# A three-part decoder layer on eight cores: waits carried by instructions, waits left out that others imply, and a rounding constant in bf16

## The chip, the cores and the metric

The kernel runs on all eight cores of one Trainium2 chip, one program for all of them. The metric is device time in microseconds (us) of the slowest core. TensorE is called PE here and its weight loads PEld, VectorE is DVE, ScalarE is ACT, GpSimd is POOL, and SP is the engine that issues the DMAs. Before the change the median of three runs is 505.67 us (505.32 to 507.29).

## The reference, cut to what matters

```python
x = _layernorm(x + attn(x))          # self attention: 16 heads of 16, a time bias, sigmoid gate, scores over the 128 rows
x = _layernorm(x + xattn(x, ctx))    # cross attention against ctx_1024, 16 heads of 16, output bias
x = _layernorm(x + ffn(x))           # silu(gate) * up, 256 -> 704 -> 256, fp4 grid on inputs and weights

def fp4_quant_dequant(x):            # for the inputs and the weights of all three products of the ffn
    xb = blocks of 16 along the last dim
    scale = max(max(|xb|) / 6, 1e-12)
    q = nearest value of (0, .5, 1, 1.5, 2, 3, 4, 6), with sign, of xb / scale
    return q * scale
```

x and ctx_1024 are 128 x 128 x 256, everything is float32. The self attention works on one entry of the first axis at a time (a tile of 128 rows), and its result, ordered by head ahead of entry, is reshaped to 128 x 128 x 256 before its output product. A tile of the later parts therefore needs results of all the tiles of the core before it.

## The kernel before, in words

Each core has 16 tiles of 128 rows by 256. There are two stages.

In the first stage (loop over `i`, 17 rounds) tile `i` goes through self attention: PE projects queries and keys from x split in two f16 parts, makes a first pass of the scores (`pass_one`, L311), DVE takes their maxima (`maxima`, L951, two reductions of 128x1024, one for each pair of head groups), ACT seeds the scores with the bias (L615), PE adds the exact products and the shift (L321, L328), ACT takes the exponentials (L590), PE multiplies with v (L345) and turns the result (L351), DVE divides (L957, L963), and SP writes it to a DRAM tensor `ctx_dram`. In the first 12 rounds DVE and POOL also bring one of 12 pieces of the ffn weights to the fp4 grid: `scale_blocks` (L908 to L913), `rounding_constants` (L917, L918), the addition of the constant (L1022), and on POOL its subtraction (L818). The constant is a power of two times 1.5 * 2^22; adding and subtracting it rounds. After that DVE makes the low halves of the next tile's queries and keys (`low_heads_a`, L927 and L932).

In the second stage (loop over `r`, 20 steps) five jobs run on five different tiles in each step, with the names `o` (output projection of the self attention and the first norm), `sc` (queries and scores of the cross attention), `cx` (its values and the second norm), `ga` (gate and up products) and `dn` (the down product and the third norm). The order of the work on each engine is that of the code; nothing reorders it. What orders the engines against each other is semaphores alone: every engine has its own list of instructions, `then_inc` raises a semaphore at an instruction's end, and `wait_ge` holds the engine's list until the semaphore has the count. In the kernel before, every `wait_ge` is an instruction of its own that stands ahead of the one that needs it. The helper `at_least` is such a wait where the count is above zero. Most of the second kind guard a buffer that is written again. The ring of `dve_step` and `pool_step` (`mark`, `ready`, `link`) is a wait of an engine on its own earlier instruction, wherever one reads what the one before wrote.

DVE's list for a step of the second stage is, from the cross attention's output on: the residual `r_n` (L1041), its statistics (L1045, L1049) around the two maxima (L951), the second norm (L1053), and then the rounding of x (`round_x`) woven with that of the first half of h (`round_h[0]`), class `Rounding`: block maxima L1062, L1067, reciprocal L1072, L1075, division L1080, exponents L1084, constants L1089, addition L1093, subtraction L1214, scaling L1219. The rounded x goes to ACT (L723, high part), POOL (L879, low part) and PE (L357, turned), and from there through ACT (L736) into the gate and up products (L298).

The built program before holds 972 wait instructions on PE, 1165 on DVE, 915 on ACT and 425 on POOL, beside the instructions that compute.

## Time and profile before

| | |
|---|---|
| median of three runs | 505.67 us |
| span of the profiled execution, slowest core | 504.1 us |
| spans of the eight cores | 496.3 to 504.1 us |
| PE busy | 406.3 us, 81% |
| DVE busy | 387.8 us, 77% |
| ACT busy | 312.0 us, 62% |
| POOL busy | 191.0 us, 38% |
| moved by DMA | 19.00 MB |

The profiled execution is one of its own; the profile gives it by its span, from the first to the last instruction of the slowest core, 504.1 us. The three runs of the table are timed from outside, and their median is 1.6 us above that span. In the profile a row of the time line gives the start, the duration, the engine, the line, what is written from what, and in square brackets how long the engine sat idle before it and what ended that. A row of the chain of waits gives the start, the duration and the piece: an engine and line that worked, a name with a q (DVEq) for an instruction that the engine's sequencer handles alone, here a wait, or "issue" for time in which nothing that the profile shows was waited for.

### The profile page before, as it was taken

Reading aid. Unit: us, or ns where it says so; the run is one execution under the profiler, and the core shown is the slowest. Engines: PE = TensorE matmul, PEld = TensorE weight load, DVE = VectorE, ACT = ScalarE, POOL = GpSimd, SP = SyncE. Lnnn points to the kernel's source line nnn. Section 1 sums busy time; section 2 is a strip of 40 time slices with the busy share of each in tenths; the row PEclk is TensorE's granted clock in tenths of the full one; section 3 lists DMA queues with packets and bytes.
Section 4 is the critical chain, followed back from the end, with each engine's and each line's share of the span. In section 5 each row is a group of like instructions: output and inputs, shape, how many; then the busy total and the mean of one; then the engine's idle time right before and its main releaser. Section 6 shows DMA issues by size and latency. Waiting matters only on the chain.

```text
span 504.1 us, 17347 instructions; the slowest of 8 cores (496.3 to 504.1 us)
## 1 busy us (share of the span) xinstructions
PE 406.3 (81%) x5892; PEld 294.3 (58%) x5892; DVE 387.8 (77%) x988; ACT 312.0 (62%) x595; POOL 191.0 (38%) x319
## 2 busy tenths in 40 slices
PE   2699898988888867869878978887887898786863
PEld 1467575756567755646656755665665565564532
DVE  3788989898732334488998898999889899888880
ACT  2378787878847573555766666576666666654232
POOL 1032313131102431116545644654563564455411
PEclk9999999999979998799999899999989999999997
DMA  7922121212622100011011011101101100000000
GB/s 205 306 102 23 14 23 15 23 14 24 133 63 29 44 22 22 2 23 23 3 33 34 12 24 33 34 2 34 34 1 33 34 13 2 12 13 12 2 11 21
DMA packets 42325, 19.00 MB, mean 38 GB/s; under 512 B 34048, under 2 KB 40192, under 8 KB 42112
## 3 DMA queue, kind: packets, MB, share of 16 engines
q1 hardware_dynamic: 42240, 17.90, 15.4%
q8 instruction: 49, 0.80, 0.7%
q14 instruction: 36, 0.29, 0.2%
HBM read 13.70 MB, written 4.19 MB: 35 GB/s over the span
## 4 chain that ended last, share of the span: by engine, by line
PE 39%; DVE 28%; issue 18%; ACT 7%; POOL 3%; DMA 2%; DVEq 1%; ACTq 0%; POOLq 0%; SPq 0%
PE scores L298 10%; DVE mx L951 8%; PE work L292 5%; PE work L282 4%; PE work L351 3%; PE work L345 3%; PE work L357 2%; PE scores L311 2%; PE work L475 2%; DMA xt_a<-xt 2%; PE scores L357 2%; PE work L298 2%; DVE q L927 1%; POOL xq L879 1%; DVE wnorm L913 1%
## 5 line engine op out<-in xcount | busy, mean ns | idle before, releaser
L951 DVE TENSOR_REDUCE mx<-scores 128x8 bf16<-128x1024 f32 x64 | 76.1, 1214 | 0.9 <-PE scores L311 0.9
L298 PE MATMUL scores<-wgu,xqt 128*128 128x352 f16 x384 | 62.3, 312 | 1.8 <-ACT xqt L736 1.8
L590 ACT ACTIVATE e<-scores 128x1024 f32<-128x1024 f32 x64 | 62.3, 1034 | 1.8 <-PE scores L328 1.6
L298 PEld LDWEIGHTS scores<-wgu,xqt 128*128 128x128 f16 x384 | 37.4, 98 | 20.9 <-issue 2.4
L580 ACT ACTIVATE q<-work,qk_scale 128x256 f16<-128x256 f32 x96 | 40.2, 474 | 13.7 <-PE work L527 10.4
L345 PE MATMUL work<-e,v 128*32 128x128 f32 x1024 | 41.8, 298 | 5.5 <-issue 3.0
L475 PE MATMUL work<-wdn,hqt 128*128 128x256 f16 x288 | 37.8, 280 | 9.4 <-ACT hqt L763 9.4
L615 ACT ACTIVATE scores<-bias_kq 128x1024 f32<-128x1024 f32 x32 | 32.8, 1024 | 17.3 <-DVE mx L951 17.2
L818 POOL TENSOR_TENSOR wnorm<-wnorm,wmagic 128x384 f32<-128x384 f32 x12 | 11.9, 996 | 72.7 <-DVE wnorm L1022 72.7
L763 ACT ACTIVATE hqt<-work 128x768 f16<-128x768 f16 x32 | 24.2, 807 | 22.3 <-PE work L357 22.3
L475 PEld LDWEIGHTS work<-wdn,hqt 128*128 128x128 f16 x288 | 26.7, 100 | 16.5 <-issue 11.7
L597 ACT ACTIVATE mt<-work 128x512 bf16<-128x512 bf16 x32 | 19.0, 593 | 26.9 <-PE work L335 26.9
L345 PEld LDWEIGHTS work<-e,v 128*32 128x32 f32 x1024 | 27.9, 116 | 12.9 <-issue 11.1
L282 PE MATMUL work<-xt_a,wself 128*128 128x128 f16 x384 | 32.6, 237 | 0.0
L873 POOL TENSOR_TENSOR x<-x,x 128x256 f16<-128x256 f32 x16 | 11.6, 722 | 48.7 <-ACT x L777 48.7
L879 POOL TENSOR_TENSOR xq<-xq 128x256 f16<-128x256 f32 x16 | 10.8, 672 | 48.0 <-ACT xq L723 48.0
L850 POOL TENSOR_TENSOR hq<-tg,hs 128x352 f32<-128x352 f32 x30 | 26.3, 877 | 6.0 <-POOL tg L848 5.5
L848 POOL TENSOR_TENSOR tg<-tg,hm 128x352 f32<-128x352 f32 x30 | 28.0, 934 | 1.4 <-DVE tg L1093 1.4
L1106 DVE SCALAR_TENSOR_TENSOR hh<-th,scores 128x352 f32<-128x352 f32 x32 | 16.5, 516 | 15.3 <-ACT th L693 15.3
L282 PEld LDWEIGHTS work<-xt_a,wself 128*128 128x128 f16 x384 | 27.7, 107 | 0.0
L857 POOL TENSOR_TENSOR hq<-hq 128x352 f16<-128x352 f32 x30 | 25.6, 854 | 3.9 <-ACT hq L699 3.1
L357 PE MATMUL scores<-ident,x 128*128 128x128 f16 x64 | 6.5, 228 | 23.3 <-ACT e L590 18.3
(164 smaller groups left out, 1064.2 us busy)
## 6 DMA issues: line engine op xcount, KB each, us to landing
wraw<-w_ffn SPq DMA_DIRECT2D x3, 768.0 KB, 16.4
xt_a<-xt SPq DMA_DIRECT2D x4, 512.0 KB, 15.6
x_o<-x SPq DMA_DIRECT2D x16, 128.0 KB, 2.6
ctx_dram<-ctx SPq DMA_DIRECT2D x16, 128.0 KB, 4.3
wraw<-ctxt SPq DMA_DIRECT2D x4, 512.0 KB, 9.1
att<-ctx_dram SPq DMA_DIRECT2D x16, 128.0 KB, 3.0
out<-y_sb SPq DMA_DIRECT2D x16, 128.0 KB, 1.7
wself<-w_self SPq DMA_DIRECT2D x2, 512.0 KB, 8.8
```

The costliest lines, as they stand in the source:

```text
L282: ins = pe.matmul(to[:, cols], w[:, w_part, c // KC, kc, (c % KC) * P:(c % KC + 1) * P], src[:, x_part, kc, :], start=(not biased and kc = ...
L298: ins = pe.matmul(to[:, 0:width], lhs[:, x_part, c, :], w(w_part, c), start=(c == 0 and n == 0), stop=(c == KC - 1 and n == len(PARTS) - 1))
L345: ins = pe.matmul(to[c0:c0 + ROWS, (h // 4) * P:(h // 4 + 1) * P], a.v[:, side, h, :], a.e[:, g, idx, :], start=True, stop=True)
L357: ins = pe.transpose(to16[:, (first + c) * P:(first + c + 1) * P], src[:, part, c * P:(c + 1) * P], ident16[:, :])
L475: ins = pe.matmul(bank[0][:, 0:D], hqt16[:, h_part, c * P:(c + 1) * P], wdn[:, w_part, c, :], start=(n == 0 and c == 0), stop=(n == len(PA ...
L580: ins = act.activation(flat(a.q[:, side, part, m, :, :]), src[:, 0:KC * P], ACT.Copy, scale=qk_scale[:, m:m + 1])
L590: act.activation(t.e[:, 2 * pair:2 * pair + 2, :, :].rearrange("p g h n -> p (g h n)"), scores[:, 2 * pair:2 * pair + 2, :].rearrange("p g ...
L615: return act.activation(scores[:, 2 * pair:2 * pair + 2, :].rearrange("p g (h n) -> p (g h) n", n=P), table[:, :].unsqueeze(1).broadcast_t ...
L848: link(pool.tensor_tensor(tg[:, half, :], tg[:, half, :], hm[:, half, :], ALU.subtract))
L850: pool.tensor_tensor(blocks(hq[:, half, :]), blocks(tg[:, half, :]), spread(hs[:, half, 0, :]), ALU.mult).then_inc(s["hf" + str(half)], 1)
L857: pool.tensor_tensor(hq16[:, 1, to], hq[:, half, :], hq16[:, 0, to], ALU.subtract)\
L951: dve.tensor_reduce(at[:, 2 * pair:2 * pair + 2, :, 0], scores[:, 2 * pair:2 * pair + 2, :].rearrange("p g (h k) -> p g h k", k=P), AX_X, ...
```

## The change

A class `Carried` is put between the code and each of the four computing engines. Its `wait_ge` first looks whether this engine has already waited for this semaphore at this count or more, and then does nothing. Otherwise it keeps the wait. The next computing instruction takes the wait that is kept, as a condition of its own (`_wait_ge`), with no instruction for it. Where two or more waits come ahead of one instruction, all but the last are still instructions of their own, in the order of the code, and the last is carried. The SP engine is left as it was.

Eighteen `at_least` lines go, on all four engines, which guard a buffer that another wait of the same engine already implies.

The rounding constants `wmagic`, `xm_c` and `hm` are bf16 instead of f32. The exponent is cut out of the upper 16 bits of each f32 value (a view with a step of two elements) with a mask of 16 bits.

The built program after holds 207 wait instructions on PE, 126 on DVE, 24 on ACT and 33 on POOL.

```diff
+class Carried:
+    def __init__(self, engine):
+        self.engine, self.wait, self.passed = engine, None, {}
+
+    def wait_ge(self, sem, count):
+
+        if self.passed.get(sem.name, 0) >= count:
+            return
+        self.passed[sem.name] = count
+        if self.wait:
+            self.engine.wait_ge(*self.wait)
+        self.wait = sem, count
+
+    def carry(self, ins):
+        if self.wait:
+            ins._wait_ge(*self.wait)
+            self.wait = None
+        return ins
+
+    def matmul(self, *a, **k):
+        return self.carry(self.engine.matmul(*a, **k))
...
-EXPONENT = 0x7F800000
+EXPONENT = 0x7F80
...
-        wmagic = sb("wmagic", [P, 2, PIECE])
+        wmagic = sb("wmagic", [P, 2, PIECE], BF16)
...
-        xm_c = sb("xm_c", [P, D])
+        xm_c = sb("xm_c", [P, D], BF16)
...
-        hm = sb("hm", [P, 2, HALF])
+        hm = sb("hm", [P, 2, HALF], BF16)
...
+        def upper(ap):
+
+            return ap.bitcast(U16).rearrange("p (n two) -> p n two", two=2)[:, :, 1]
...
-        def _(pe):
+        def _(engine):
+            pe = Carried(engine)
+
...
-                    at_least(pe, "ct_a", i - 1)
...
-                    at_least(act, "tok_a", i - 1)
...
-                    at_least(act, "x1_split", o)
-                    at_least(act, "stat_n", o - 2)
...
-                    at_least(pool, "xt_ps_b", o)
...
-                link(dve.tensor_scalar(magic.bitcast(U32), norm.bitcast(U32), EXPONENT, None, ALU.bitwise_and))
+                link(dve.tensor_scalar(magic.bitcast(U16), upper(norm), EXPONENT, None, ALU.bitwise_and))
...
-                at_least(dve, "mt_ps_" + n, tile)
...
-                    at_least(dve, "xq_split", cx)
```

The order of the computing instructions stays as it is on every engine; what moves are the waits. In the three pieces below a name in "waits" is a semaphore for which the engine waits right ahead of that instruction, by whatever form of wait. Lines of the change are those of the class `Carried`, since every instruction is now made there.

The first place is DVE in a step of the second stage, the division, the constants and the scaling of x (`xn_c`, `xm_c`, `xq`) woven with those of the first half of h (`tg`, `hm`). Before:

```order
L1080 TENSOR_TENSOR xn_c<-x,xs_c 128x256 [waits dve_step]
L1075 TENSOR_SCALAR hs<-hs 128x22 [waits hf0]
L1084 TENSOR_SCALAR xm_c<-xn_c 128x256 [waits dve_step]
L1089 TENSOR_SCALAR xm_c<-xm_c 128x256 [waits dve_step]
L1080 TENSOR_TENSOR tg<-hh,hs 128x352 [waits dve_step]
L1093 TENSOR_TENSOR xn_c<-xn_c,xm_c 128x256 [waits dve_step]
L1084 TENSOR_SCALAR hm<-tg 128x352 [waits dve_step]
L1214 TENSOR_TENSOR xn_c<-xn_c,xm_c 128x256 [waits dve_step]
L1089 TENSOR_SCALAR hm<-hm 128x352 [waits dve_step]
L1219 TENSOR_TENSOR xq<-xn_c,xs_c 128x256 [waits dve_step,xq_split]
```

After:

```order
L116 TENSOR_TENSOR xn_c<-x,xs_c 128x256 [waits dve_step]
L113 TENSOR_SCALAR hs<-hs 128x22 [waits hf0]
L113 TENSOR_SCALAR xm_c<-xn_c 128x256 [waits dve_step]
L113 TENSOR_SCALAR xm_c<-xm_c 128x256 [waits dve_step]
L116 TENSOR_TENSOR tg<-hh,hs 128x352
L116 TENSOR_TENSOR xn_c<-xn_c,xm_c 128x256 [waits dve_step]
L113 TENSOR_SCALAR hm<-tg 128x352 [waits dve_step]
L116 TENSOR_TENSOR xn_c<-xn_c,xm_c 128x256 [waits dve_step]
L113 TENSOR_SCALAR hm<-hm 128x352 [waits dve_step]
L116 TENSOR_TENSOR xq<-xn_c,xs_c 128x256 [waits dve_step]
```

Here one wait goes from the division of h and one from the scaling of x; each other wait is now part of its instruction, and none is left as an instruction of its own.

The second place is ACT at the end of a step and the start of the next: the turned maxima (`mt`), the first norm (`x`, `x_16`), the exponentials (`e`), the turned x (`xt_b`) and the high part of the rounded x (`xq`). Before:

```order
L597 ACTIVATE mt<-work 128x512 [waits mt_ps_b,score_b1]
L768 ACTIVATE v<-wnorm 128x16x16 [waits pv_b]
L703 ACTIVATE x<-r_o,shift_o,rstd_o 128x256 [waits x1_split,stat_n,shift_o]
L777 ACTIVATE x_16<-x 128x256 [waits x1,xt_ps_b]
L590 ACTIVATE e<-scores 128x1024 [waits score_b0,pv_b]
L590 ACTIVATE e<-scores 128x1024 [waits score_b1,pv_b]
L718 ACTIVATE xt_b<-scores 128x512 [waits xt_ps_b,q_ps_b]
L723 ACTIVATE xq<-xq 128x256 [waits xq_c,xt_ps_c]
```

After:

```order
L104 ACTIVATE mt<-work 128x512 [waits mt_ps_b]
L104 ACTIVATE v<-wnorm 128x16x16
L104 ACTIVATE x<-r_o,shift_o,rstd_o 128x256 [waits shift_o]
L104 ACTIVATE x_16<-x 128x256 [waits x1]
L104 ACTIVATE e<-scores 128x1024 [waits score_b0]
L104 ACTIVATE e<-scores 128x1024 [waits score_b1]
L104 ACTIVATE xt_b<-scores 128x512 [waits xt_ps_b]
L104 ACTIVATE xq<-xq 128x256 [waits xq_c]
```

Every instruction has at most one wait left, which it carries.

The third place is PE in a step of the second stage, where the maxima `mx` are turned after the first two thirds of the down product (`wdn`, `hqt`). Before:

```order
L475 MATMUL work<-wdn,hqt 128x256 [waits ht0]
L475 MATMUL work<-wdn,hqt 128x256 x5
L475 MATMUL work<-wdn,hqt 128x256 [waits ht0]
L475 MATMUL work<-wdn,hqt 128x256 x5
L335 MATMUL work<-ident_bf,mx 128x128 [waits q_low_b,k_low,max_b0,max_b1,stat_o,ht1]
L335 MATMUL work<-ident_bf,mx 128x128 x3
L321 MATMUL scores<-q,xt_a 128x128 x48
```

After:

```order
L98 MATMUL work<-wdn,hqt 128x256 [waits ht0]
L98 MATMUL work<-wdn,hqt 128x256 x11
L101 MATMUL work<-ident_bf,mx 128x128 [waits q_low_b,max_b0,max_b1,ht1]
L101 MATMUL work<-ident_bf,mx 128x128 x3
L98 MATMUL scores<-q,xt_a 128x128 x48
L98 MATMUL work<-wdn,hqt 128x256 x6
```

The second wait for `ht0` goes, and of the six waits ahead of the turned maxima four are left: three are instructions of their own, the last one, for `ht1`, is carried.

## Rows read from the trace of the kernel before

**Rows 1.** The page's head: the span of the slowest core.
```profile
span 504.1 us, 17347 instructions; the slowest of 8 cores (496.3 to 504.1 us)
```

**Rows 2.** The chain that ended last, on the page: share of the span by engine.
```profile
PE 39%; DVE 28%; issue 18%; ACT 7%; POOL 3%; DMA 2%; DVEq 1%; ACTq 0%; POOLq 0%; SPq 0%
```

**Rows 3.** The head of the same chain cut to 300:318, and to 450:504.
```profile
by line: issue 20.0%; PE scores L298 19.9%; PE work L292 9.6%; PE work L351 6.1%; DVE mx L951 6.1%; PE work L357 4.6%; POOL xq L879 3.8%; PE scores L311 3.8%; DVE xq L1219 2.4%; ACT xq L723 2.4%; DVE x L1053 2.4%; DVE xn_c L1080 2.2%; PE sc
...
by line: issue 22.9%; PE work L475 10.8%; PE work L385 10.4%; POOL tg L848 3.4%; POOL rstd_f L827 3.3%; ACT hqt L763 3.0%; POOL hq L857 3.0%; DVE hs L1067 2.0%; DVE mx L951 2.0%; PE scores L298 2.0%; DVE hh L1106 1.8%; DVE st_f L1045 1.6%; 
```

**Rows 4.** Pieces of the chain between DVE lines L913 and L917: start, us, what.
```profile
100.16 0.05 issue
100.21 0.02 DVEq L191
100.23 0.05 issue
```

**Rows 5.** Time line of DVE, a tile of the first stage: start us, us, what.
```profile
95.55 2.35 DVE L951 TENSOR_REDUCE mx<-scores 128x8 bf16<-128x1024 f32 x2
...
99.55 0.56 DVE L913 TENSOR_TENSOR wnorm<-wraw,wblock 128x384 f32<-128x384 f32 x1
100.28 0.36 DVE L917 TENSOR_SCALAR wmagic<-wnorm 128x384 uint32<-128x384 uint32 x1 [0.17 <-DVE wnorm L913]
100.75 0.36 DVE L918 TENSOR_SCALAR wmagic<-wmagic 128x384 f32<-128x384 f32 x1
101.21 0.56 DVE L1022 TENSOR_TENSOR wnorm<-wnorm,wmagic 128x384 f32<-128x384 f32 x1
...
103.55 0.42 DVE L963 TENSOR_TENSOR ctx<-work,rden 128x256 f32<-128x256 f32 x1 [0.17 <-DVE rden L957]
103.89 1.22 DVE L951 TENSOR_REDUCE mx<-scores 128x8 bf16<-128x1024 f32 x1
```

**Rows 6.** Time line of DVE, a tile of the first stage without a weight piece.
```profile
128.75 2.35 DVE L951 TENSOR_REDUCE mx<-scores 128x8 bf16<-128x1024 f32 x2
...
134.22 0.88 DVE L927 SCALAR_TENSOR_TENSOR q<-work,qk_scale,q 128x256 f16<-128x256 f32 x2 [2.07 <-ACT k L585]
...
136.44 2.35 DVE L951 TENSOR_REDUCE mx<-scores 128x8 bf16<-128x1024 f32 x2
```

**Rows 7.** Time line of DVE, a step of the second stage.
```profile
306.56 0.42 DVE L1041 TENSOR_TENSOR r_n<-work,x 128x256 f32<-128x256 f32 x1 [0.18 <-PE work L292]
...
312.36 0.29 DVE L1084 TENSOR_SCALAR xm_c<-xn_c 128x256 uint32<-128x256 uint32 x1
312.76 0.29 DVE L1089 TENSOR_SCALAR xm_c<-xm_c 128x256 f32<-128x256 f32 x1
312.97 0.99 DVE L1080 TENSOR_TENSOR tg<-hh,hs 128x352 f32<-128x352 f32 x1
...
315.06 0.42 DVE L1219 TENSOR_TENSOR xq<-xn_c,xs_c 128x256 f32<-128x256 f32 x1
...
324.09 0.42 DVE L1041 TENSOR_TENSOR r_n<-work,x 128x256 f32<-128x256 f32 x1 [0.18 <-PE work L292]
```

**Rows 8.** Time line of ACT, the same step.
```profile
312.28 0.42 ACT L777 ACTIVATE x<-x 128x256 f16<-128x256 f32 x1
...
315.63 0.42 ACT L723 ACTIVATE xq<-xq 128x256 f16<-128x256 f32 x1 [0.60 <-DVE xq L1219]
```

**Rows 9.** Time line of POOL, the same step.
```profile
312.90 0.69 POOL L873 TENSOR_TENSOR x<-x,x 128x256 f16<-128x256 f32 x1 [3.13 <-ACT x L777]
316.19 0.67 POOL L879 TENSOR_TENSOR xq<-xq 128x256 f16<-128x256 f32 x1 [2.61 <-ACT xq L723]
```

**Rows 10.** Pieces of the chain, the same step, from POOL to PE.
```profile
316.87 0.25 issue
317.12 0.38 PE scores L357 x4
```

**Rows 11.** Time line of PE, near the end of the first stage.
```profile
140.25 1.94 PE L345 MATMUL work<-e,v 128*32 128x128 f32 x32 [2.95 <-issue]
```

46 lines of the change are left out of this document (30 added, 16 removed).

## The prediction, made before the changed kernel ran

> **What bounds the kernel now.** I read the chain of waits first. By engine it is 39% PE, 28% DVE and 18% "issue", time in which nothing that the profile shows was waited for [rows 2]. Of the 504.1 us span [rows 1] that is some 91 us. No engine is busy throughout; the kernel is bound by hand-overs, and the question is what lies in them.
>
> The chain in small answers it. Between two DVE instructions that depend on each other stands a wait of the sequencer: 0.02 us, then 0.05 us until the next thing starts, be it a second wait or the instruction [rows 4]. On the time line, L918 ends at 101.11 and L1022, with one wait, starts at 101.21: a gap of 0.10 us. L913 ends at 100.11 and L917, with two waits, starts at 100.28: 0.17 us. Where the waits were met long before, the next instruction starts 0.08 us ahead of the end of the one before it: `ctx` ends at 103.97, the maxima start at 103.89 [rows 5]. So one wait instruction on the path costs 0.07 us, and the first one of a link has about 0.03 us ahead of it for the semaphore to arrive (0.10 less 0.07).
>
> Then I read which engine closes the loop in each stage. In the first stage a tile takes 8.34 us (95.55 to 103.89) [rows 5], and DVE is never idle there but for such gaps. A tile without a weight piece takes 7.69 us, and DVE then waits 2.07 us for ACT's keys [rows 6]. So DVE is the bound with a weight piece, and a loop through ACT stands 0.65 us behind it. In the second stage a step takes 17.53 us (324.09 less 306.56) [rows 7], and the loop passes from PE (`r_n` starts 0.18 us after it) through 8.9 us of DVE to the end of `xq` at 315.48, ACT at 315.63 [rows 8], POOL at 316.19 [rows 9] and PE at 317.12 [rows 10]. 20.0% of it is issue, and 22.9% of the last 54 us [rows 3].
>
> **What a carried wait is worth.** The trace before has no instruction that carries a wait, so the price of a single link is bounded. It cannot fall under the 0.03 us of arrival, which saves 0.07; and if the instruction is only read once its wait is met, the 0.05 us behind the wait stay too, 0.08 in all, which saves 0.02. I take 0.05 saved, 0.05 left, nearer to the first, since nothing has to be decoded once the semaphore comes. A link of two waits that keeps both becomes one wait instruction and a carried one: it goes from 0.17 to 0.10, saving 0.07. The same holds on ACT and POOL.
>
> The Trainium skill, "Perfetto Trace Analysis", section "DVE / Act Engine Instruction", puts an instruction into a wait queue before its semaphores are satisfied, so that the sequencer reads on; by it the saving is at the upper end. Another page of the Trainium skill speaks against the change: "VectorE: DVE Perf Modes", section "The DRAIN you can't avoid", says of chained operations that "the semaphore costs nothing extra here". The rows disagree as to the wait, 0.10 against -0.08 us; by that rule DVE's dependent links would stay as they are, which is the second rival below.
>
> **The first stage.** Per tile with a weight piece, between L908 and L1022: six links, five of one wait and one of two (L917). Five by 0.05 are 0.25, and one by 0.07 is 0.07. The link from `rden` to `ctx`, idle 0.17 [rows 5], keeps its second wait (for the DMA out): 0.07. The other links on DVE are met early and hidden by DVE's own work. The constants L918, now bf16 in and out: L918 takes 0.36 us for 384 elements, while the two-input operations L913 and L1022 take 0.56. The smaller L1089 takes 0.29 for 256 [rows 5, 7], so 128 elements cost 0.07, and 384 cost 0.20 of the 0.36. If 16 bits double the rate again 0.10 goes; if not, nothing. I take 0.10. The exponents L917 read with a step of two: I take no change. If they fell to the rate of the two-input operations they would cost 0.20 more, which is the far end. Sum 0.25 + 0.07 + 0.07 + 0.10 = 0.49 us per tile, 7.85 left, still above the 7.69 of the other loop, which itself shortens. Eleven such tile periods: 5.4 us. The other loop gains 0.07 at `q` and 0.07 at `ctx`, and 0.03 from the maxima to ACT, 0.17; three tiles: 0.5.
>
> **The second stage.** Per step: PE to `r_n`, two waits, 0.18: 0.07. The single link from `r_n` to its statistics: 0.05. From there to the division of h (`tg`, L1080, 312.97) DVE has four single links (`x`, `xs_c`, and the exponents and constants of `xm_c`), the last from 312.65 to 312.76, which give 0.20, and the bf16 constants 0.07. But that division takes 0.99 us [rows 7] where the 384-wide ones take 0.56 [rows 5]: POOL's L873 runs from 312.90 to 313.59 [rows 9], and DVE gets on only when POOL is nearly done. So POOL's path counts there: ACT's `x` ends at 312.70 [rows 8] and POOL starts at 312.90 with two waits, of which one goes: 0.12. Ahead of it stand ACT's `x_16` and `mt` (two waits to one, 0.07 each) and PE's turned maxima, where one wait goes and one is carried behind the maxima: 0.10. That is 0.36, and I take 0.35 for the stretch. The bf16 constants of h: 0.09. `xq` to ACT, 315.48 to 315.63, two waits to one carried: 0.09. ACT to POOL, 316.05 to 316.19: 0.05. POOL to PE, 0.25 of issue [rows 10] with two waits, to one: 0.09. PE between 317.12 and `r_n` at 324.09 works through without a gap, so nothing there. Sum 0.07 + 0.05 + 0.35 + 0.09 + 0.09 + 0.05 + 0.09 = 0.79 us per step, 4.5%. Sixteen tiles pass with some 14.5 whole periods: 11.5 us. Own DVE links without POOL's hold would give 0.71, so the term doesn't hang on which of the two leads.
>
> **The rest.** From the end of the first stage to the first full step (some 46 us) the chain is mostly PE and few links: half the rate of the second stage, 2.3%, 1.1 us. The last 54 us have more links than a full step: 0.79 us of 3.5 us of issue per step is 23%, and 23% of the 12.4 us of issue there is 2.8 us. The start hangs on DMAs: 0.3 us. Waits on PE that are met early are hidden by its queue; so are the eighteen guards that go, other than counted above. Nothing is added to SP. If PE's cover were gone (a matmul that waits holds those behind it, as before), nothing changes, as its order is kept.
>
> Sum: 5.4 + 0.5 + 11.5 + 1.1 + 2.8 + 0.3 = 21.6 us. Against the profiled 504.1 that is 482.5, and with the 1.6 us to the median of the three runs, 505.67 - 21.6 = 484.1 us.
>
> One thing outside the sum: PE sits 2.95 us at 137 us for nothing that the profile names, and the matmuls behind it take 1.94 us for 32 [rows 11]. All engines have fewer instructions after the change. If that stall is one of instruction supply under the large loads, it could go or move: 3 us either way, in the range.
>
> **The rivals.**
>
> *Larger.* The links fall to 0.03 us and the division of h gets ahead of POOL. First stage: 0.35 + 0.14 + 0.10 = 0.59, by 11: 6.5, and 0.5. Second stage: 0.79 with 0.02 more in six links, 0.12, and the hold of 0.99 - 0.52 = 0.47 gone: 1.38, by 14.5: 20.0. The rest grows by a half, 6.3. Sum 33.3: 472 us. For it: POOL starts only 0.07 us ahead of DVE. Against: POOL's path shortens more than DVE's.
>
> *DVE's links are the pipe's own.* Then only the hand-overs between engines and bf16 count: first stage 0.10 by 11, 1.1, and 0.3; second stage 0.07 + 0.07 + 0.09 + 0.09 + 0.05 + 0.09 = 0.46, by 14.5: 6.7; rest 1.5. Sum 9.6: 496 us. Against it: the second wait of L917 shows 0.07 by itself.
>
> *It doesn't do what it says.* If a carried wait costs what its own instruction did, only the dropped waits and bf16 are left: 1.1 + 14.5 by (0.16 bf16 + 0.07 by 3 dropped) = 5.4, together 6.5: 499 us. Little speaks for it but that no row shows a carried wait.
>
> *Slower.* The place is DVE's stretch between `r_n` and `xq`. POOL's nine tensor operations a step now start nearer to DVE's two-input and two-rate ones, each costing DVE 0.47 us as at 312.97. All that the change gains, 21.6 us over 14.5 steps, is 1.5 us a step, so it decides from three more such holds per step on. With four: 58 by 0.47 = 27.3 less 21.6: 511 us. For it: one hold a step is there. Against: POOL's work in that stretch is that one instruction.
>
> **How the numbers follow.** Forecast 0.57, larger 0.16, DVE's own 0.12, no effect of carrying 0.08, slower 0.05, and 0.02 for a gain that something eats whole. A measurement of this kernel can tell about 0.5%, 2.5 us, from no change. All but the last two are faster by more than that; leaving room for a weaker form of each: faster 0.90, same 0.05, slower 0.05. The range: low 471, the larger case with a microsecond for the stall; high 497, the pipe's case. What lies above 497 holds 0.13 to 0.15 and little lies below 471. 484.1 is the predicted time.
>
> **What would show it.** The link L918 to L1022 at about 0.05 us, L913 to L917 at 0.10. The first stage's tile at 7.85 us, the second stage's step at 16.7. The constants at 0.26 us for 384 and 0.23 for 256, the exponents as before. DVE to ACT to POOL to PE behind `xq` 0.23 us shorter. Issue at about 15% of the chain. The forecast is wrong if a single link stays at 0.08 or more, if the exponents take 0.5 us, or if DVE's busy time grows through holds by POOL.

## The result, and the profile after

The changed kernel takes 467.7 us (median of 4 runs, 467.12 to 468.19), and the kernel before 505.5 us on the same chip. The ratio is 0.9251, with an interval of 0.923 to 0.9272. The forecast was 484.1 us with a range of 471 to 497: the direction was right, and the gain of 37.8 us is more than the 21.6 us forecast and lies outside the range. In some executions the cores of one die run longer at a lower granted clock (e12 has one of 505.04 us, four of its cores at 0.81 to 0.85, beside four of 472.0 to 472.95); the ratios leave such executions out, a median may hold them.

The page of the changed kernel (from its first three parts, the chain by engine, and the granted clock by slices):

```profile
span 466.4 us, 14260 instructions; the slowest of 8 cores (462.9 to 466.4 us)
...
PE 398.8 (86%) x5892; PEld 286.6 (61%) x5892; DVE 374.0 (80%) x988; ACT 311.4 (67%) x595; POOL 187.7 (40%) x319
...
PEclk9789999999999998799999999999999999998997
...
PE 42%; DVE 37%; ACT 10%; DMA 4%; issue 4%; POOL 1%; SPq 0%; DVEq 0%; POOLq 0%; ACTq 0%
```

"Issue" was 18% of the chain before [rows 2] and is 4% now; 15% was forecast. DVE is busy for 13.8 us less (387.8 to 374.0) and PE for 7.5 us less, and both lie idle for less: DVE for 92 us of the span instead of 116. Most of what went is the time between the instructions. That is to be read on the time line of DVE. Its columns are start us, us of one, engine, line, operation, tiles and shapes. First a tile of the first stage, which answers to [rows 5]:

```profile
91.58 2.35 DVE L122 TENSOR_REDUCE mx<-scores 128x8 bf16<-128x1024 f32 x2
...
95.36 0.56 DVE L116 TENSOR_TENSOR wnorm<-wraw,wblock 128x384 f32<-128x384 f32 x1
96.03 0.36 DVE L113 TENSOR_SCALAR wmagic<-wnorm 128x384 uint16<-128x384 uint16 x1
96.42 0.26 DVE L113 TENSOR_SCALAR wmagic<-wmagic 128x384 bf16<-128x384 bf16 x1
96.72 0.56 DVE L116 TENSOR_TENSOR wnorm<-wnorm,wmagic 128x384 f32<-128x384 f32 x1
...
99.33 2.35 DVE L122 TENSOR_REDUCE mx<-scores 128x8 bf16<-128x1024 f32 x2
```

The tile takes 7.75 us (91.58 to 99.33) where it took 8.34. The constants end at 96.68 and the addition behind them starts at 96.72: a link whose one wait is carried is 0.04 us, where it was 0.10. The link of two waits, from 95.92 to 96.03, is 0.11 where it was 0.17. The exponents still take 0.36 us with their step of two, and the constants in 16 bits take 0.26 instead of 0.36.

Then a step of the second stage on DVE (the fourth row is the constants of x, the fifth the division of h), which answers to [rows 7]; in square brackets the idle time of the engine ahead of the row, and who ended it:

```profile
284.24 0.42 DVE L116 TENSOR_TENSOR r_n<-work,x 128x256 f32<-128x256 f32 x1 [0.37 <-PE work L98]
284.70 0.43 DVE L128 BATCH_NORM_STATS2 st_n<-r_n 128x6 f32<-128x256 f32 x1
...
289.56 0.29 DVE L113 TENSOR_SCALAR xm_c<-xn_c 128x256 uint16<-128x256 uint16 x1
289.89 0.23 DVE L113 TENSOR_SCALAR xm_c<-xm_c 128x256 bf16<-128x256 bf16 x1
290.03 0.99 DVE L116 TENSOR_TENSOR tg<-hh,hs 128x352 f32<-128x352 f32 x1
...
292.03 0.41 DVE L116 TENSOR_TENSOR xq<-xn_c,xs_c 128x256 f32<-128x256 f32 x1
...
300.62 0.42 DVE L116 TENSOR_TENSOR r_n<-work,x 128x256 f32<-128x256 f32 x1 [0.37 <-PE work L98]
```

and the hand-overs of the same step through ACT, POOL and PE, which answer to [rows 8 to 10]:

```profile
289.93 0.71 POOL L116 TENSOR_TENSOR x<-x,x 128x256 f16<-128x256 f32 x1 [2.70 <-ACT x L104]
292.48 0.42 ACT L104 ACTIVATE xq<-xq 128x256 f16<-128x256 f32 x1 [0.16 <-DVE xq L116]
292.97 0.67 POOL L116 TENSOR_TENSOR xq<-xq 128x256 f16<-128x256 f32 x1 [2.33 <-ACT xq L104]
293.70 0.40 PE L101 MATMUL scores<-ident,xq 128*128 128x128 f16 x4
```

A step takes 16.38 us (284.24 to 300.62) where it took 17.53; 16.7 was forecast. Start against start, and beside what the prediction gave for the same piece:

| piece of a step | before, us | after, us | gained | forecast |
|---|---|---|---|---|
| `r_n` to `st_n` | 0.53 | 0.46 | 0.07 | 0.05 |
| `st_n` to the division of h | 5.88 | 5.33 | 0.55 | 0.35 |
| the division of h to `xq` on DVE | 2.09 | 2.00 | 0.09 | 0.09 |
| `xq` on DVE to `xq` on ACT | 0.57 | 0.45 | 0.12 | 0.09 |
| ACT to POOL | 0.56 | 0.49 | 0.07 | 0.05 |
| POOL to PE | 0.93 | 0.73 | 0.20 | 0.09 |
| PE to the next `r_n` | 6.97 | 6.92 | 0.05 | 0.07 |
| sum | 17.53 | 16.38 | 1.15 | 0.79 |

Where the 37.7 us of the two profiled spans (504.1 and 466.4) went, from the starts of the score maxima and of `r_n` on the profiled core of each kernel:

| stretch | before, us | after, us | gained | forecast |
|---|---|---|---|---|
| up to the first maxima | 20.96 | 21.50 | -0.5 | 0.3 |
| maxima of tile 0 to those of tile 14 | 115.48 | 108.87 | 6.6 | 5.9 |
| tile 14 to tile 15 | 12.93 | 7.84 | 5.1 | outside the sum, up to 3 |
| tile 15 to the first `r_n` | 48.45 | 44.25 | 4.2 | 1.1 |
| first to last `r_n` (15 periods) | 267.51 | 248.80 | 18.7 | 11.5 |
| last `r_n` to the end | 38.76 | 35.14 | 3.6 | 2.8 |

Two of these need their own rows. Between tiles 14 and 15 stood the stall of [rows 11], behind which the attention matmuls of one head pair came in 1.94 us. In the changed kernel the same work of PE comes 7.51 us apart with no stall and at full length of 1.08:

```profile
131.18 1.08 PE L98 MATMUL work<-e,v 128*32 128x128 f32 x32
138.69 1.08 PE L98 MATMUL work<-e,v 128*32 128x128 f32 x32
```

And two of the steps before were longer than the others, 18.48 and 18.69 us. The windows of before over one of them (270.5 to 289.0 us) show the engines' busy us with their counts, then the granted clock as a share of 2.4 GHz, the DMA share and GB/s:

```profile
262.00:279.00 17.00, 14.22 (x194) 10.20 (x184) 15.50 (x43) 11.68 (x23) 9.45 (x16) 1.00 0.10 26
279.00:283.00 4.00, 4.00 (x40) 3.38 (x40) 3.89 (x12) 2.23 (x6) 2.65 (x4) 0.57 0.00 0
```

For some 3.4 of those 4 us the clock stood at its lower level of 1.2 GHz. The same windows of after:

```profile
262.00:279.00 17.00, 15.29 (x203) 10.93 (x202) 15.78 (x46) 12.39 (x25) 9.95 (x17) 1.00 0.08 25
279.00:283.00 4.00, 4.00 (x30) 2.75 (x29) 3.32 (x10) 2.85 (x8) 3.67 (x7) 1.00 0.00 0
```

PE was busier and its clock stayed at 2.4 GHz. Over all eight cores: of the steps in the middle of the stage, five cores of the kernel before have two or three long ones, and no core of the changed kernel has any. With 15 periods of 1.15 us the steps account for 17.3 of the 18.7 us. The two long ones are worth 2.1 us (0.95 and 1.16 above 17.53); 0.9 of that is given back in the first two periods, which are long in both kernels (19.41 and 18.22 us before, 18.69 and 17.57 after), and the last ones add 0.2. That leaves the 1.4.

### The profile page after: what moved, and what is told of

Read it like the earlier page. It is cut to its first block, busy times and chain, and to the rows that moved or that the text cites. A ratio compares the mean times of both kernels' runs of the same rounds, so it can differ in the third digit from the quotient of the medians.

```text
span 466.4 us, 14260 instructions; the slowest of 8 cores (462.9 to 466.4 us)
## 1 busy us (share of the span) xinstructions
PE 398.8 (86%) x5892; PEld 286.6 (61%) x5892; DVE 374.0 (80%) x988; ACT 311.4 (67%) x595; POOL 187.7 (40%) x319
## 4 chain that ended last, share of the span: by engine, by line
PE 42%; DVE 37%; ACT 10%; DMA 4%; issue 4%; POOL 1%; SPq 0%; DVEq 0%; POOLq 0%; ACTq 0%
PE work L98 21%; PE scores L98 15%; DVE mx L122 13%; PE work L101 5%; ACT e L104 3%; DMA wself<-w_self 3%; DVE q L119 3%; PE scores L101 2%; DMA wraw<-ctxt 2%; DVE wnorm L116 2%; ACT scores L104 2%; DVE r_n L116 1%; DVE st_n L128 1%; DVE wmagic L113 1%; DVE tg L116 1%
## 5 line engine op out<-in xcount | busy, mean ns | idle before, releaser
L98 PE MATMUL scores<-wgu,xqt 128*128 128x352 f16 x384 | 63.3, 316 | 0.9 <-ACT xqt L104 0.9
L98 PEld LDWEIGHTS scores<-wgu,xqt 128*128 128x128 f16 x384 | 37.7, 99 | 20.7 <-ACT xqt L104 1.6
L98 PE MATMUL work<-e,v 128*32 128x128 f32 x1024 | 40.0, 288 | 1.4 <-ACT e L104 1.4
L98 PEld LDWEIGHTS work<-e,v 128*32 128x32 f32 x1024 | 26.1, 113 | 8.4 <-issue 3.0
L98 PE MATMUL work<-xt_a,wself 128*128 128x128 f16 x384 | 31.0, 230 | 0.0
L116 POOL TENSOR_TENSOR hq<-tg,hs 128x352 f32<-128x352 f32 x30 | 28.1, 937 | 2.4
L116 POOL TENSOR_TENSOR xq<-xq 128x256 f16<-128x256 f32 x16 | 10.8, 672 | 42.8 <-ACT xq L104 42.8
L98 PEld LDWEIGHTS work<-xt_a,wself 128*128 128x128 f16 x384 | 26.4, 104 | 0.0
L116 POOL TENSOR_TENSOR tg<-tg,hm 128x352 f32<-128x352 f32 x30 | 25.7, 855 | 1.2 <-DVE tg L116 1.1
L98 PE MATMUL scores<-bias_qk,ident 128*128 128x512 f16 x64 | 19.8, 392 | 5.5 <-ACT k L104 2.8
```

The costliest lines, as they stand in the source:

```text
L98: return self.carry(self.engine.matmul(*a, **k))
L116: return self.carry(self.engine.tensor_tensor(*a, **k))
```

## The experiments

Twelve kernels ran, in three groups, each beside the kernel before on the same chip, on three chips in all. Where a kernel is set against the changed one, the us are the difference of the two ratios by 505.

### The three parts of the change, each by itself

**e1_bf16_alone**: the kernel before with the constants in 16 bits, every wait as it was.

```diff
-        wmagic = sb("wmagic", [P, 2, PIECE])
+        wmagic = sb("wmagic", [P, 2, PIECE], BF16)
...
-                link(dve.tensor_scalar(magic.bitcast(U32), norm.bitcast(U32), EXPONENT, None, ALU.bitwise_and))
+                link(dve.tensor_scalar(magic.bitcast(U16), upper(norm), EXPONENT, None, ALU.bitwise_and))
```

> The kernel before with only the three rounding constants in bf16; every wait an instruction as before. If the constants are worth what the trace after shows for them (0.26 against 0.36 us for 384 elements twelve times, 0.10 and 0.06 us for each of the two on DVE's path in a step of the second stage), 1.2 + 2.3 us: about 502 us. If the shorter constants are hidden behind waits that now come later, 505. If bf16 also changes when GpSimd and VectorE hold each other up, more than 5 us either way.

Measured: ratio 0.9988 (0.9966 to 1.0009), no difference. The constants did get shorter, and the steps went from 17.53 to 17.46 us, less than the 0.16 expected. But every core has three or four long steps, of 18.8 us, against none to three before. One of them on the time line of its profiled core, and the window inside it:

```profile
270.35 0.43 DVE L1045 TENSOR_TENSOR r_n<-work,x 128x256 f32<-128x256 f32 x1 [0.18 <-PE work L296]
...
289.16 0.42 DVE L1045 TENSOR_TENSOR r_n<-work,x 128x256 f32<-128x256 f32 x1 [0.18 <-PE work L296]
```

```profile
279.00:283.00 4.00, 4.00 (x44) 3.39 (x41) 3.79 (x12) 1.98 (x6) 2.74 (x5) 0.57 0.00 0
```

So the part's gain, some 0.07 by 15 and 0.8 us in the first stage, was given back by one or two more stretches at 1.2 GHz, 1.3 us each.

**e2_carry_alone**: the kernel before with the class `Carried` on the four engines, but its test on `passed` left out; every wait is kept, the last one of each instruction carried; constants in 32 bits.

```diff
-        if self.passed.get(sem.name, 0) >= count:
-            return
-        self.passed[sem.name] = count
         if self.wait:
             self.engine.wait_ge(*self.wait)
         self.wait = sem, count
```

> The kernel before with the waits carried, but none left out (all guards stay, nothing is skipped when already waited for) and f32 constants. Theory of the links (an instruction that carries its wait starts 0.04 us after the semaphore's cause where it stood 0.10 off): most of the gain is here, 25 us, about 480 us, and links with a second, guarding wait stay 0.07 us longer than after the whole change. Rival, fewer instructions: the gain goes with the number of wait instructions left, and this one has more of them left than after the change, so it gets half, about 487.

Measured: ratio 0.9398 (0.9374 to 0.9421), 30.4 us of 505. This is the bulk of the change. It is more than the 25 us that were expected. DVE's time line (core 0):

```profile
95.22 0.56 DVE L113 TENSOR_TENSOR wnorm<-wraw,wblock 128x384 f32<-128x384 f32 x1
95.89 0.36 DVE L110 TENSOR_SCALAR wmagic<-wnorm 128x384 uint32<-128x384 uint32 x1
96.28 0.36 DVE L110 TENSOR_SCALAR wmagic<-wmagic 128x384 f32<-128x384 f32 x1
96.68 0.56 DVE L113 TENSOR_TENSOR wnorm<-wnorm,wmagic 128x384 f32<-128x384 f32 x1
```

The single links are 0.03 and 0.04 us (96.25 to 96.28, 96.64 to 96.68), the one of two waits is 0.11. A tile takes 7.86 us, a step 16.67 (cores 0, 1, 6 and 7), and tiles 14 to 15 take 7.5 to 8.6.

**e3_drop_alone**: the changed kernel's shorter list of waits, each of them issued as an instruction of its own; constants in 32 bits.

```diff
         self.passed[sem.name] = count
-        if self.wait:
-            self.engine.wait_ge(*self.wait)
-        self.wait = sem, count
+        self.engine.wait_ge(sem, count)
```

> The waits that others imply are left out, all others are instructions of their own as before, f32 constants. Theory of the links: only second and third waits on the path go, some four per step of the second stage at 0.07 us: 4 us, about 501. Rival, fewer instructions (supply of instructions and the sequencer's time are what counts): 10 us or more, 495 or less, and the stall of TensorE near 137 us goes.

Measured: ratio 0.9786 (0.9763 to 0.9809), 10.8 us. Its DVE time line in the first stage:

```profile
91.72 0.36 DVE L111 TENSOR_SCALAR wmagic<-wnorm 128x384 uint32<-128x384 uint32 x1 [0.17 <-DVE wnorm L114]
92.18 0.36 DVE L111 TENSOR_SCALAR wmagic<-wmagic 128x384 f32<-128x384 f32 x1
92.65 0.56 DVE L114 TENSOR_TENSOR wnorm<-wnorm,wmagic 128x384 f32<-128x384 f32 x1
```

The links are as before (0.10 and 0.11, and 0.17 idle ahead of the exponents) and the tile stays at 8.34 us: what is left out there was not on DVE's path. The gain is elsewhere. A step takes 17.31 us instead of 17.53, 0.22 by 15, which is 3.3 us; and tiles 14 to 15 take 7.7 to 9.2 us on the eight cores, where before it is 7.8 to 13.8. The 10.8 us are what the rival expected, not the 4 us of the links: the steps gave their 3.3, and most of the rest came, on the mean of the cores, as 2.4 in the stall, 2.4 behind the last `r_n` and 1.2 between the stages. No core has a long step in the middle of the stage.

**e4_all_but_bf16**: the changed kernel with the constants in 32 bits (the edit of e1 the other way round).

> The whole change but for the constants, which stay f32. Theory: 3.5 us slower than the whole change, 471 us, the stall near 137 us and the stretches of half clock in the second stage stay away. Rival (bf16 matters more with the links gone, since VectorE's chain is now the bound everywhere): 5 us or more slower, 473 or above.

Measured: ratio 0.9299 (0.9283 to 0.9316), 35.4 us. The 16 bits are so worth 2.4 us on top of the rest, in a kernel with few stretches at the lower clock, and 0.6 us (not told from none) in the kernel before. Carrying and dropping, 30.4 and 10.8 us alone, give 41.2 as a sum and 35.4 together. The stall between tiles 14 and 15, 3.5 us over 7.7 on the mean of the cores and 6 on the worst, is counted in both: e2 takes 3.2 us of it and e3 2.4.

### Carrying undone on one engine at a time

In each, the changed kernel issues the waits of the named engine as instructions of their own; the list of waits and their order stay:

```diff
+        if self.alone:
+            self.engine.wait_ge(sem, count)
+            return
         if self.wait:
             self.engine.wait_ge(*self.wait)
         self.wait = sem, count
```

**e5_dve_waits_alone**

> The changed kernel, but VectorE's waits are instructions of their own again (what other waits imply stays left out, and the constants stay bf16). Theory of the links: VectorE's single links go back from 0.04 to 0.10 us; first stage 7.76 to about 8.25 us per tile, 11 times, 5.5; second stage 16.38 to about 16.95 per step, 15 times, 8.5; the tail 1.5: together 15.5, about 483 us. Rival (VectorE's gaps are its pipe's own, carrying on the other engines brought the gain): under 3 us, 470.

Measured: ratio 0.9489 (0.9462 to 0.9515), 12.0 us above the changed kernel. The tile is at 8.24 us, 0.49 above; the step at 16.70, only 0.33 above. The rival by which DVE's links are the pipe's own would have left both as they were. The step was expected 0.57 above; where the missing part went is on its time line:

```profile
299.13 0.50 DVE L117 TENSOR_SCALAR xm_c<-xm_c 128x256 bf16<-128x256 bf16 x1
299.56 0.51 DVE L120 TENSOR_TENSOR tg<-hh,hs 128x352 f32<-128x352 f32 x1
```

DVE comes later to the division of h, which takes 0.51 us here; POOL's `x` (298.82 to 299.55) now lies beside the constants, and they are held for only 0.27 us (0.50 less 0.23). In the changed kernel the division is held for 0.48 (0.99 less 0.51). So a later DVE pays less of the hold.

**e6_pe_waits_alone**

> The changed kernel, but TensorE's waits are instructions of their own again. Theory of the links: 0.15 to 0.25 us per step of the second stage behind GpSimd's low half of the rounded x, 3 us, and 0.05 to 0.1 per tile of the first, 1 us, a little around the end of the first stage: 472 us. The program of TensorE grows by some 460 instructions; if its supply under the loads is what made the stall near 137 us, the step from the maxima of tile 14 to those of tile 15 rises from 7.5 to 8 on some cores to 8 to 9. Rival (TensorE's early weight loads behind carried waits are the main thing): 10 us or more, 478 or above.

Measured: ratio 0.9307 (0.9289 to 0.9325), 2.8 us above. The step is 0.13 longer, all of it between POOL and PE. The time line under the large loads (first two rows) and between POOL and PE (last two), and then the window around the first two:

```profile
130.02 1.08 PE L102 MATMUL work<-e,v 128*32 128x128 f32 x32
...
140.60 1.08 PE L102 MATMUL work<-e,v 128*32 128x128 f32 x32
...
295.87 0.67 POOL L120 TENSOR_TENSOR xq<-xq 128x256 f16<-128x256 f32 x1 [1.89 <-ACT xq L108]
296.74 0.39 PE L105 MATMUL scores<-ident,xq 128*128 128x128 f16 x4
```

```profile
128.00:142.00 14.00, 11.92 (x205) 8.23 (x205) 8.38 (x15) 8.90 (x15) 2.01 (x3) 0.88 0.58 151
```

From the end of POOL's instruction (296.54) to the matmul are 0.20 us with one wait as an instruction; carried it is 0.06 (293.64 to 293.70), and before, with two waits, 0.26. So on PE the first wait as an instruction costs 0.14 us, twice what it costs on DVE, and a second one 0.06 more. And the stall is back: 10.58 us between the matmuls that stand 7.51 apart in the changed kernel, with PE busy for 11.92 of the 14 us and some of them below full clock. On the eight cores tiles 14 to 15 take 7.9 to 10.7 us.

**e7_act_pool_waits_alone**

> The changed kernel, but ScalarE's and GpSimd's waits are instructions of their own again. Theory of the links: 0.06 us each at the high and at the low half of the rounded x, and about as much at the norm's square root: 0.15 to 0.2 per step, 15 times, 2.7, and in the stage between the two and in the tail 2: 472 us. Rival (their links are hidden, as neither engine is the bound): 469 or less.

Measured: ratio 0.9343 (0.9327 to 0.936), 4.6 us above. The step is 0.17 longer: DVE to ACT behind `xq` takes 0.10 us instead of 0.04, ACT to POOL 0.14 instead of 0.07. Tiles 14 to 15 take 7.6 to 9.1 us.

The three together are 19.4 us, and the whole of carrying in the presence of the rest is 24.6 (e3 against e4). Some 5 us need more than one engine's waits to be undone. On the mean of the cores 3 of them lie in the second stage: from the first to the last `r_n` it is 13.0 us between e3 and e4, and 9.8 for the three added up (a step 0.78 against 0.33 + 0.13 + 0.17 = 0.63). Tiles 14 to 15 have no part in it, 1.2 us against 1.4. Why the steps take more together than one by one was not measured.

### The stall between tiles 14 and 15

**e8_before_loads_spread**: the kernel before with its four loads of `ctxt`, 0.5 MB each, issued at four rounds instead of all at one.

```diff
-                if i == PIECES:
-                    sp.wait_ge(s["wq_rounded"], PIECES)
-                    for n in range(TILES // XT_LOAD):
-                        tiles = slice(n * XT_LOAD, (n + 1) * XT_LOAD)
-                        sp.dma_start(mem_t[:, tiles, :], ctxt[:, tiles]).then_inc(s["mem_in" + str(n)], 16)
+                if i in (4, 7, 9, 12):
+                    n = (4, 7, 9, 12).index(i)
+                    sp.wait_ge(s["wq_rounded"], (3, 6, 8, 11)[n])
+                    tiles = slice(n * XT_LOAD, (n + 1) * XT_LOAD)
+                    sp.dma_start(mem_t[:, tiles, :], ctxt[:, tiles]).then_inc(s["mem_in" + str(n)], 16)
```

> The kernel before, but the four loads of ctx_1024 are issued one by one in rounds 4, 7, 9 and 12 of the first stage, as soon as the weight pieces whose place they take are rounded, and not all four at round 12. Theory (TensorE's stall near 137 us is its instructions coming late behind 2 MB of loads): the step from tile 14 to tile 15 is 7.7 us on every core, where it was 7.8 to 13.8, and the time falls by 3 to 5 us, to 501. Rival (the stall comes from somewhere else, or moves to another load): no change, 505.

Measured: ratio 0.9913 (0.9895 to 0.9931), 4.4 us. Tiles 14 to 15 take 7.68 to 7.70 us on all eight cores, and nothing else changed (the step is 17.53):

```profile
130.57 1.08 PE L345 MATMUL work<-e,v 128*32 128x128 f32 x32
138.26 1.08 PE L345 MATMUL work<-e,v 128*32 128x128 f32 x32
```

So the four loads at once make the stall, and the stall alone is worth 4.4 us. The window of before, 137 to 141 us, shows what they do: PE busy for 1.05 of 4 us, the DMA engines full.

```profile
137.00:141.00 4.00, 1.05 (x24) 0.98 (x26) 2.25 (x3) 1.72 (x3) 0.67 (x1) 0.81 1.03 294
```

**e10_pe_fillers**: the changed kernel with 459 waits added on PE that were met long before (`init_done`), one behind each instruction that carries a wait.

```diff
+    def fill(self):
+        if self.filler:
+            self.engine.wait_ge(*self.met)
+            self.filler = False
...
     def matmul(self, *a, **k):
+        self.fill()
         return self.carry(self.engine.matmul(*a, **k))
```

> The changed kernel with 459 waits added on TensorE that were met long before, each one behind an instruction that carries a wait; the carried waits stay. TensorE's program is as long as in the run with its waits alone, but no link changes. Theory (the stall near the end of the first stage is the supply of TensorE's instructions behind the loads): tile 14 to tile 15 goes from 7.5 to 8.1 us back to 8 to 10.7 on most cores as it was there, with steps of the second stage at 16.38 to 16.45: 468.5 to 469.5 us. Rival (there it was the links, and where they stand): tile 14 to 15 stays at 7.5 to 8.1, 467.7.

Measured: ratio 0.9326 (0.9291 to 0.936), 3.8 us above the changed kernel, where 0.8 to 1.8 were expected. Tiles 14 to 15 take 7.5 to 9.6 us instead of 7.5 to 8.2, though no added wait holds anything. The step is 0.05 longer as well, so the fillers are not wholly free and do not isolate the supply of instructions. What the runs together show is an order, in the time of tiles 14 to 15 above that of the tiles ahead of them. With 972 of PE's waits as instructions, in the kernel before, it is up to 6.1 us and 3.5 on the mean of the cores. With 666, in e3, e6 and e10, it is up to 1.5, 3.2 and 2.1, and 1.1, 1.4 and 0.9 on the mean; with 433, in e2, up to 1.1 and 0.3; with 207, in the changed kernel, up to 0.7 and 0.25. Single cores of e7 and e12 reach 1.5 us with 207 as well, but there ACT sits idle for over 2 us until a load of `ctxt` lands, and PE waits for ACT.

The DMA records of the traces say what PE lacked. They hold packets of the kind "instruction", 16 KB each, on queue 8. On core 6 of the kernel before they start every 5 to 8 us up to 126.0, and the next only at 137.8. These are the queues in its window 127.5 to 137.8, in which the only packets are those of the loads and of `ctx`, and the instruction queue in the window 137.8 to 139.2 (packets, MB, share of 16 engines):

```profile
q1 hardware_dynamic: 2407, 1.41, 71.2%
...
q8 instruction: 1, 0.02, 5.7%
```

PE stops at 137.30, that packet ends at 139.10, and PE goes on at 140.25. So it is on every core that stalls in the kernel before (seven) and in e1 (six): such a packet ends between 136.6 and 139.9 us, and PE goes on 1.0 to 1.5 us behind its end. On the three cores that don't stall (5 of before, 3 and 4 of e1) it had ended by 133.6. In e6 and e10 the twelve stalls over 0.7 us end 1.3 to 1.6 us behind such a packet too. So the rows have PE out of instructions, whose transfer came late beside the loads; no run moved that transfer alone.

### Versions beyond the change

**e9_late_wait_carried**: the changed kernel, but where an instruction has several waits, those on buffers being free come first, as instructions, and the wait that comes last is the one carried. The number of waits is the same.

```diff
-        if self.wait:
-            self.engine.wait_ge(*self.wait)
-        self.wait = sem, count
+        self.waits.append((sem, count))
...
+    def carry(self, ins_of):
+        waits = sorted(self.waits, key=lambda w: w[0].name not in self.guards)
+        self.waits = []
+        for w in waits[:-1]:
+            self.engine.wait_ge(*w)
+        ins = ins_of()
+        if waits:
+            ins._wait_ge(*waits[-1])
         return ins
```

> The changed kernel, but where several waits stand ahead of one instruction, those that guard a buffer are made instructions and the one that comes last in time is carried (wo_n and not x1 at the residual, max_b1 and not ht1 at the turned maxima, and so on). The count of instructions is the same. Theory of the links: the residual starts 0.05 us behind TensorE and not 0.11, the path through the turned maxima to GpSimd gains 0.05, the first stage gains 0.07 at the keys and at the context: 0.06 to 0.12 per step and 0.1 per tile, together 2 to 3 us, 465 us. Rival (which of the waits is carried doesn't matter, only how many there are): no change, 467.7.

Measured: 463.42 us (462.72 to 463.71), ratio 0.9181 (0.9143 to 0.9219). It is the fastest version that ran, 3.5 us below the changed kernel by the ratios and 4.3 by the medians, where 2 to 3 were expected. Two of its links:

```profile
94.21 0.56 DVE L121 TENSOR_TENSOR wnorm<-wraw,wblock 128x384 f32<-128x384 f32 x1
94.81 0.36 DVE L118 TENSOR_SCALAR wmagic<-wnorm 128x384 uint16<-128x384 uint16 x1
...
279.77 1.03 PE L103 MATMUL work<-wcross,cn_n 128*128 128x256 f32 x4
280.84 0.42 DVE L121 TENSOR_TENSOR r_n<-work,x 128x256 f32<-128x256 f32 x1 [0.30 <-PE work L103]
```

The two-wait link to the exponents is 0.04 us (94.77 to 94.81) where the changed kernel has 0.11 (95.92 to 96.03), and PE to `r_n` is 0.04 (280.80 to 280.84). Tiles 0 to 14 take 106.8 to 107.5 us on the eight cores (107.3 to 109.1 in the changed kernel), the step 16.33 instead of 16.38. The step gave only the low end of what was expected (0.06 to 0.12). By the means of the cores 1.5 us come from tiles 0 to 14 and 1.6 from behind the last `r_n`. The rival, by which only the number of waits counts, falls.

**e12_reduce_under_gpsimd**: the changed kernel with DVE's order altered, so that a reduction lies beside POOL's `x` and the division of h comes after it.

```diff
                     round_x.constants()
                     if ga is not None:
-                        round_h[0].divide(hh[:, 0, :])
+                        dve.wait_ge(s["h1"], ga + 1)
+                        round_h[1].maxima(hh[:, 1, :])
                     rounded = mark(round_x.add())
                     if ga is not None:
-                        round_h[0].exponents()
+                        round_h[0].divide(hh[:, 0, :])
...
                     if ga is not None:
+                        round_h[0].exponents()
+                        round_h[0].constants()
                         round_h[0].add().then_inc(s["rnd0"], 1)
-                        dve.wait_ge(s["h1"], ga + 1)
-                        round_h[1].maxima(hh[:, 1, :])
```

> The changed kernel with another order on VectorE: while GpSimd makes the low half of x1, VectorE takes the block maxima of the second half of h, and the division of the first half of h goes behind the addition to x; the exponents, constants and addition for h go behind xq. Theory (VectorE is held by GpSimd in two-input operations, 0.45 us a step on the loop, and a reduction is not held): a step of 16.38 becomes about 16.0 to 16.1, 15 times: 462 to 463 us. Rival (the hold isn't GpSimd's, or it moves to the next operation): the division still takes 0.9 us somewhere on the path, no change or up to 0.2 us per step slower for the longer list ahead of xq, 467.7 to 470.

Measured: ratio 0.9359 (0.9327 to 0.9391), 5.5 us above the changed kernel where 5 below were expected. Rows of one step (core 0) and of the next:

```profile
285.35 0.42 DVE L116 TENSOR_TENSOR r_n<-work,x 128x256 f32<-128x256 f32 x1 [0.37 <-PE work L98]
...
291.05 0.71 POOL L116 TENSOR_TENSOR x<-x,x 128x256 f16<-128x256 f32 x1 [2.69 <-ACT x L104]
291.15 0.51 DVE L122 TENSOR_REDUCE hs<-hh 128x22 f32<-128x352 f32 x1
...
291.96 0.51 DVE L116 TENSOR_TENSOR tg<-hh,hs 128x352 f32<-128x352 f32 x1
292.85 0.42 DVE L116 TENSOR_TENSOR xq<-xn_c,xs_c 128x256 f32<-128x256 f32 x1
...
293.84 1.02 DVE L116 TENSOR_TENSOR tg<-tg,hm 128x352 f32<-128x352 f32 x1
...
298.80 0.44 PE L101 MATMUL work<-small_sb,ctx 128*128 128x128 f32 x2 [0.38 <-DVE ctx L116]
```

The half that was meant worked: the reduction is not held beside POOL's instruction, the division takes 0.51 us, and `xq` starts 7.50 us after `r_n` instead of 7.79. But the addition for h, now behind `xq`, stands beside POOL's next instruction and takes 1.02 us, DVE's list behind it is later, and PE waits for `ctx`. The step is 16.75 us in place of the 16.0 to 16.1 expected. The hold is not removed by moving one operation out of its way.

**e13_all_three**: e9, e12 and the spread loads of e8 together.

> The changed kernel with the late wait carried, the other order on VectorE, and the four loads of ctx_1024 issued apart. If each does what its theory says, their sums: 2.5 and 5, and 0.5 for the loads: 460 us. If order and late wait pay for the same 0.1 us at the same place, 462.

Measured: 473.9 us, ratio 0.9389 (0.9353 to 0.9425), where 460 to 462 were expected. Tiles 14 to 15 take 7.34 us on the cores and tiles 0 to 14 106.5 to 107.6, as e9 and e8 would have it, but the step takes 17.11 us. On core 0 POOL's `x` starts at 287.28, ahead of the constants of x at 287.32, and they take 0.72 us where e12 has 0.23; the addition for h takes 1.00 beside POOL as in e12. So the earlier hand-overs brought a second hold into the order of e12. The spread loads on top of e9 without that order were not run; by tiles 14 to 15 of e9 (7.34 to 8.26) they could give less than 1 us.

## Why the prediction came out as it did

**Right.** What bounds the kernel (hand-overs, issue of 18% of the chain) and what a wait instruction costs on DVE's path, 0.07 us: the two-wait link went from 0.17 to 0.11. The constants at 0.26 and 0.23 us and the exponents unchanged, to the hundredth. The first stage's tile, 7.75 for 7.85. The loop of the second stage closes through the same four engines, and POOL still holds the division of h for 0.99 us. PE's 7 us to `r_n` gave nothing beside that link. The end within 0.8 us, 3.6 for 2.8.

**Wrong, in five terms.** The first costs about a microsecond. What took the time out of the range are the other four: 7.2 us in the steps, 5.1 in the stall, which was kept out of the sum, and 3.1 between the stages.

1. *The price of a single link.* 0.05 us was taken as left, from bounds of 0.03 to 0.08. The rows show 0.03 to 0.04 in e2 and in the changed kernel, the lower bound. The step that failed was to take the middle. Here the Trainium skill, "Perfetto Trace Analysis", section "DVE / Act Engine Instruction", has the instruction already queued when its semaphores come; the trace agrees, with the link at the 0.03 to 0.04 that arrival alone takes. The other rule that was weighed, that of "VectorE: DVE Perf Modes" in the Trainium skill, section "The DRAIN you can't avoid", that the semaphore costs nothing extra, does not hold for a wait issued by itself: e5, which puts only DVE's waits back, costs 12.0 us.

2. *The stretch of the step, 0.35 against 0.55 us*, and with it 0.20 by 15, or 3 us. It went by POOL's path into the division. On the time lines DVE's and POOL's paths have shortened alike (POOL starts 0.10 us ahead of DVE now, 0.07 before), and there were more links on them than were counted. On DVE the small operations of the scales (`xs_c` to `xn_c`, 1.46 to 1.32 us), which were held to be hidden, gave 0.14, and the way from `st_n` to `x` (2.78 to 2.66) 0.12. On POOL's path its own wait gave 0.13, as forecast, but what lies ahead of ACT's `x_16` 0.45, where 0.24 was counted.

3. *The waits of PE.* POOL to PE was priced at 0.09 us by DVE's prices and gave 0.20. Two things were missed: both of its waits leave as instructions (the second is implied by others, the first is carried), and on PE the carried one saves 0.14 (e6) and the implied one 0.06. That is another 1.6 us.

4. *The stretch between the stages, 1.1 against 4.2 us* on the profiled pair, and 3.1 from the cores' medians (47.4 to 44.3). The other 1.1 us are the clock: the granted clock of the stretch is 0.93 on the profiled core before and 0.96 on the one after, and cores of before with 0.96 take 47.4 to 47.5 us. The step that failed is the half rate, taken because the stretch was "mostly PE and few links". At one clock it gave 6.5%, the same share as the second stage's step (1.15 of 17.53, 6.6%). The links in it are those of all engines: on the cores with the same 0.96, putting back PE's waits costs 0.8 us there (e6), ACT's and POOL's 0.7 (e7) and DVE's 0.5 (e5).

5. *What was left outside the sum.* The stall was named and its cause, the supply of instructions, rightly suspected, but it was given 3 us either way and no term of the sum; it was worth 5.1 us on the profiled core and 4.4 by e8. And the long steps at the lower clock, 1.4 us here, were not read at all: the steps of [rows 7] are one of the common ones, and the two long ones were passed over.

The missed amounts: 0.7 in the first stage, 7.2 in the steps (0.36 by 15 is 5.4, the long ones 1.4, and 0.4 for 15 periods where 14.5 were counted), 3.1 between the stages, 5.1 in the stall, 0.8 at the end, less 0.8 at the start, together 16.1 us, which is the difference of 37.7 to 21.6.

**The rivals.** "DVE's links are the pipe's own" (496 us) falls by e5 and by e2's rows. "It doesn't do what it says" (499) falls by e2, which is only that part and gives 30.4 us. "Slower", by further holds, falls: the division of h takes 0.99 us in both kernels, and the longest of the others, the exponents of the second half of h, 0.74 before and 0.81 after. That such holds can take a gain of this size back is seen in e12, in another order. "Larger" (472) had the right link, 0.03 us, and comes nearest, but its chief term, the division of h getting ahead of POOL, did not come. The changed kernel lies below it through the stall and PE's waits. The range was too narrow on that side, as it held a single microsecond for the stall and half of the rate between the stages.

## What to carry over

Count the waits that stand as instructions of their own between dependent instructions, and price them per engine from two neighbouring links, one with a wait and one with two. Carry the wait that comes last and issue those for free buffers ahead of it: e9 shows some 4 us more for the same number of waits. Where an engine stands idle under large loads with "issue" for a cause, look among the DMA packets for those of the instructions, and spread the loads, and put such a stall into the sum rather than beside it.

## What the runs showed of the hardware

- A wait as an instruction on the path costs 0.06 to 0.07 us on DVE, ACT and POOL (links of 0.10 to 0.14 against 0.04 to 0.07 when carried) and 0.14 on PE (0.20 against 0.06), where a second one adds 0.06 (0.26).
- Four loads of 0.5 MB at once made PE up to 6 us late, less with fewer instructions in its program, and not at all when spread (e8). On 13 cores of before and e1 it went on 1.0 to 1.5 us behind the end of a 16 KB packet of instructions.
- POOL's instruction of 0.7 us stretches the DVE instructions beside it (the division of h from 0.51 to 0.99, the constants in bf16 from 0.23 to 0.50, the addition to 1.02), but not the reduction beside it in e12 (0.51).
- A saving of 0.07 us a step, in e1, came with more stretches at 1.2 GHz and no gain; the changed kernel, with PE busier (15.29 of 17 us against 14.22), has none in the same place. What makes the difference is left open.
